# Two-layer preactivated convolution: first image's loads reordered, row transform one turn earlier, fillers in the column transform

**Profile.** One profiled execution on the slowest core, in us unless ns is written; L12 is line 12 of the kernel. 1 busy time (PEld: TensorE's weight loads), 2 busy tenths in 40 slices (PEclk: granted clock), 3 DMA queues, 4 the chain that ended last, 5 costly groups with the idle time before them and its releaser, 6 DMA issues.

```text
span 2560.9 us, 65376 instructions
## 1 busy us (share of the span) xinstructions
PE 2395.4 (94%) x27748; PEld 1942.5 (76%) x27748; DVE 1812.0 (71%) x3219; ACT 1263.3 (49%) x2194; POOL 720.1 (28%) x984
## 2 busy tenths in 40 slices
PE   1799999999999999999999999999999999999997
PEld 1498695977859688695978869688695977869686
DVE  2377676877768677686877768677686777768755
ACT  1256354554636456354654636456353554636344
POOL 3615123151320415123141420415122151330410
PEclk8799999999999999999999999999999999999989
DMA  9504517063360724518063360714517063360403
GB/s 258 181 19 134 132 53 213 8 174 85 96 170 14 208 45 117 149 47 219 14 183 70 106 159 18 215 35 125 141 56 209 6 179 81 95 171 14 120 1 67
DMA packets 221702, 280.77 MB, mean 110 GB/s; under 512 B 15589, under 2 KB 212709, under 8 KB 212965
## 3 DMA queue, kind: packets, MB, share of 16 engines
q1 hardware_dynamic: 219680, 275.05, 40.0%
q10 hardware_dynamic: 1732, 1.54, 0.2%
HBM read 209.42 MB, written 67.11 MB: 108 GB/s over the span
## 4 chain that ended last, share of the span: by engine, by line
PE 75%; DVE 16%; issue 3%; ACT 2%; SPq 2%; POOL 0%; DMA 0%; DVEq 0%; POOLq 0%; ACTq 0%
PE pw L1069 15%; PE pw L1048 13%; PE ps L971 9%; PE ps L1121 7%; DVE u L636 6%; PE ps L1027 6%; DVE s_x L622 6%; PE ps L977 5%; PE ps L1094 4%; PE ps L987 3%; PE pw L890 3%; PE pw L955 2%; PE pw L911 2%; PE pw L927 2%; DVE s_x L603 1%
## 5 line engine op out<-in xcount | busy, mean ns | idle before, releaser
L421 POOL TENSOR_TENSOR pairs<-s_x 128x504 f32<-128x504 f32 (+1 forms) x272 | 278.6, 1024 | 1025.8 <-DMA s_x<-in_x_dram 814.0
L1048 PE MATMUL pw<-fwd,xp 100*128 100x100 f32 x4096 | 548.1, 279 | 13.4 <-issue 7.0
L622 DVE COPY s_x<-pw 64x400 f32<-64x400 f32 x768 | 440.2, 573 | 131.8 <-PE pw L1048 122.6
L1048 PEld LDWEIGHTS pw<-fwd,xp 100*128 100x128 f32 x4096 | 513.8, 197 | 22.7 <-DVE s_x L622 10.1
L771 ACT COPY xp<-ps 100x512 f32<-100x512 f32 x512 | 298.1, 586 | 293.1 <-PE ps L1027 291.7
L1069 PE MATMUL pw<-wf,s_x 128*128 128x128 f32 x3200 | 394.9, 279 | 1.6
L1069 PEld LDWEIGHTS pw<-wf,s_x 128*128 128x128 f32 x3200 | 371.1, 192 | 4.9 <-issue 4.1
L806 ACT COPY u<-pw 128x512 f32<-128x512 f32 (+1 forms) x416 | 235.5, 570 | 255.6 <-PE pw L1069 255.6
L636 DVE TENSOR_TENSOR u<-ps,u 100x512 f16<-100x512 f32 x512 | 313.3, 683 | 47.4 <-ACT u L817 44.5
L1027 PE MATMUL ps<-ident,s_x 128*100 128x128 f32 x2048 | 322.8, 285 | 16.1 <-DVE s_x L603 15.6
L502 DVE BATCH_NORM_STATS2 st<-xr 128x6 f32<-128x512 f32 x512 | 318.1, 682 | 22.5 <-DMA xr<-in_x_dram 18.1
(11 more groups left out here) (83 smaller groups left out, 2347.9 us busy)
## 6 DMA issues: line engine op xcount, KB each, us to landing
xr<-in_x_dram SPq DMA_DIRECT2D x64, 1024.0 KB, 15.9
out_dram<-xr SPq DMA_DIRECT2D x64, 1024.0 KB, 10.0
s_x<-in_x_dram SPq DMA_DIRECT2D x496, 128.0 KB, 3.0
xp<-in_x_dram SPq DMA_DIRECT2D x128, 256.0 KB, 5.3
u<-in_x_dram SPq DMA_DIRECT2D x128, 256.0 KB, 5.1
wf<-in_p_w_dram SPq DMA_DIRECT2D x1, 3200.0 KB, 12.6
xr<-in_q_w_dram SPq DMA_DIRECT2D x1, 3200.0 KB, 19.6
s_x<-in_x_dram SPq DMA_DIRECT2D x16, 96.0 KB, 2.5
```

Source lines behind the costliest of these rows:

```text
L421: pool.tensor_tensor(two[:, :, 1:W - 1], dst[:, :, 0:W - 2], dst[:, :, 2:W], ALU.add).then_inc(pool_step, 1)
L622: ins = dve.tensor_copy(dst, src[:, v])
L1048: ins = pe.matmul(pw[(m // 2) % 2][:, m % 2, PX * j:PX * j + PX], px[m % 2][0:PX, P * j:P * j + P], fwd[0:PX, :], start=True, stop=True)
```

**Old kernel.**

| | us |
|---|---|
| time, median of 3 (lowest to highest) | 2562.92 (2558.23 to 2567.65) |
| profiled execution, its time / its span | 2562.65 / 2560.9 |
| TensorE matmul busy | 2395.4 (94%) |
| VectorE busy | 1812.0 (71%) |
| ScalarE busy | 1263.3 (49%) |
| GpSimd busy | 720.1 (28%) |
| mean granted TensorE clock | 0.969 |
| GpSimd's four weight additions of the prologue, L483 | 28.01, from 75.80 on |
| first convolution matmul of the first image (L971) | starts at 99.53 |

**Task.**

```python
def _L0_conv_ref(x, conv_w, conv_b, bias):
    w2d = jnp.broadcast_to(conv_w[..., None], conv_w.shape + (K,))
    conv_out = lax.conv_general_dilated(x, w2d, window_strides=(1, 1), padding=[(pad, pad), (pad, pad)], dimension_numbers=('NCHW', 'OIHW', 'NCHW'))
    conv_out = conv_out + conv_b[None, :, None, None]
    x_fft = jnp.fft.fftn(x, axes=(2, 3))[..., :TRUNC, :TRUNC]
    w_pad = jnp.pad(w2d, ((0, 0), (0, 0), (0, H - K), (0, W - K)))
    k_fft = jnp.fft.fftn(w_pad, axes=(2, 3))[..., :TRUNC, :TRUNC]
    out_fft = jnp.einsum('bcxy,kcxy->bkxy', x_fft, k_fft)
    out = jnp.fft.ifftn(out_fft, s=(H, W), axes=(2, 3)).real
    return out + conv_out + bias
...
    # layer 1: tiles of N x N with stride M_TILE
    Xre, Xim = _t2d(tiles, None, FWD_MATS, 1.0)
    Yre = jnp.einsum('blixy,oixy->bloxy', Xre, weight_re) - jnp.einsum('blixy,oixy->bloxy', Xim, weight_im)
    Yim = jnp.einsum('blixy,oixy->bloxy', Xre, weight_im) + jnp.einsum('blixy,oixy->bloxy', Xim, weight_re)
    ore, _ = _t2d(Yre, Yim, INV_MATS, 1.0 / N)
...
x = x + _L0_conv_ref(_gn(x), L0_conv_conv_w, L0_conv_conv_b, L0_conv_bias)
x = x + _L1_conv_ref(_gn(x), L1_conv_weight_re, L1_conv_weight_im)
```

**Modification.** In the first image alone the row pairs are loaded and box-summed in another order (`FIRST_ORDER`), and its last four channel loads are issued after the first four chunks of row pairs instead of after all 17. In every image the convolution waits for the boxes that a step needs, not for all nine of VectorE; `rows_dft` runs after steps 0, 2, 4 and 6, and its last transposes run ahead of the last step's waves. `keep_busy(6)` behind the convolution goes; the column transform is done one step at a time with a filler behind each, eight steps ahead of the first mean and eight behind the second, and with 2, 4 and 4 further fillers around them. Where there is no next image the fillers run alone. The addition of the bias row in `summed` reads PSUM instead of the copy.

```diff
--- before.py
+++ after.py
@@ -34,6 +34,7 @@
 KEPT = M_TILE * M_TILE
 SPEC_SCALE = 32.0
 
+FIRST_ORDER = [0] + [c for n in range(1, GCHUNKS // 2) for c in (n, n + GCHUNKS // 2 - 1)] + [GCHUNKS - 2, GCHUNKS - 1]
 BOX_ORDER = list(range(-(-SLOTS // GCHUNK), GCHUNKS)) + list(range(-(-SLOTS // GCHUNK)))
 
 
@@ -292,6 +293,10 @@
             image(LAST, 0, True)
             image(LAST, 1, False)
 
+        def box_order(it, u):
+
+            return BOX_ORDER if it or u else FIRST_ORDER
+
         block = ctx.enter_context(nc.Block())
 
 
@@ -329,8 +334,9 @@
                         sp.dma_start(xr[u][C * h:C * h + C, lr:lr + HALF // 2, :],
                                      x_v[it, u, :, HALF * h + lr:HALF * h + lr + HALF // 2, :]).then_inc(x_in[u][part], 16)
 
-            def row_pairs(it, u, first):
-                for n, chunk in enumerate(BOX_ORDER):
+            def row_pairs(it, u, first, part=range(GCHUNKS)):
+                for n in part:
+                    chunk = box_order(it, u)[n]
                     if not first and n == 0:
 
                         sp.wait_ge(t1_full, upto(it, u - 1, T1_ALL, T1_ALL))
@@ -348,8 +354,9 @@
 
             halves(0, 0)
             rows_of_channels(0, 0, range(0, XH_BUFS))
-            row_pairs(0, 0, True)
+            row_pairs(0, 0, True, range(4))
             rows_of_channels(0, 0, range(XH_BUFS, XH_CHUNKS))
+            row_pairs(0, 0, True, range(4, GCHUNKS))
             sp.dma_start(wf[:, :, :], p_w).then_inc(weight_in, 16)
             sp.dma_start(q_in, q_w).then_inc(weight_in, 16)
             rows_of_channels(0, 1, range(XH_CHUNKS))
@@ -376,23 +383,25 @@
 
 
         DVE_BOXES = 9
-        PAD_CHUNKS = (BOX_ORDER.index(0), BOX_ORDER.index(GCHUNKS - 1))
+
+        def pad_chunks(it, u):
+
+            return box_order(it, u).index(0), box_order(it, u).index(GCHUNKS - 1)
 
         def landed(it, u, n):
 
-            dmas = 1 if n == PAD_CHUNKS[1] else 2
-            return upto(it, u, 16 * dmas, 16 * dmas)
-
-        def steps_to(n):
-
-            return 2 * (n + 1) + sum(m <= n for m in PAD_CHUNKS) + max(0, n + 1 - DVE_BOXES)
-
-        BOX_STEPS = steps_to(GCHUNKS - 1)
+            return sum(16 if n == pad_chunks(0, image)[1] else 32 for image in range(it * U + u + 1))
+
+        def steps_to(it, u, n):
+
+            return 2 * (n + 1) + sum(m <= n for m in pad_chunks(it, u)) + max(0, n + 1 - DVE_BOXES)
+
+        BOX_STEPS = steps_to(0, 0, GCHUNKS - 1)
         POOL = BOX_STEPS + 7 + len(BANDS) - 1
 
-        def box_chunk(n):
-
-            chunk = BOX_ORDER[n]
+        def box_chunk(it, u, n):
+
+            chunk = box_order(it, u)[n]
             nb = min(GCHUNK, BLOCKS - GCHUNK * chunk)
             return s[:, GCHUNK * chunk:GCHUNK * chunk + nb, :], pairs[n % 2][:, 0:nb, :]
 
@@ -404,13 +413,13 @@
                 steps = 0
                 pool.wait_ge(norm_ready, upto(it, u, 2, 1))
                 for n in range(GCHUNKS):
-                    dst, two = box_chunk(n)
+                    dst, two = box_chunk(it, u, n)
                     nb = dst.shape[1]
                     if 2 <= n < DVE_BOXES + 2:
                         pool.wait_ge(box_dve, upto(it, u, DVE_BOXES, n - 1))
                     pool.wait_ge(s_in[n], landed(it, u, n))
-                    if n in PAD_CHUNKS:
-                        lo, row = (0, 0) if n == PAD_CHUNKS[0] else (C, BLOCKS - 1)
+                    if n in pad_chunks(it, u):
+                        lo, row = (0, 0) if n == pad_chunks(it, u)[0] else (C, BLOCKS - 1)
                         if steps:
                             pool.wait_ge(pool_step, upto(it, u, POOL, steps))
                         pool.tensor_tensor(s[lo:lo + C, row, :], sm[0][lo:lo + C, 9:10].to_broadcast([C, W]),
@@ -548,15 +557,15 @@
 
             def box(it, u, n):
 
-                dve.wait_ge(pool_step, upto(it, u, POOL, steps_to(n)))
-                dst, two = box_chunk(n)
+                dve.wait_ge(pool_step, upto(it, u, POOL, steps_to(it, u, n)))
+                dst, two = box_chunk(it, u, n)
                 dve.tensor_tensor(dst, dst, two, ALU.add).then_inc(box_dve, 1)
 
             def summed(it, u):
 
                 dve.wait_ge(z_full, upto(it, u, 1, 1))
                 link(dve.tensor_copy(z_t, wide[3][:, 0:4 * C]))
-                dve.tensor_tensor(z_t[0:1, 0:C], z_t[0:1, 0:C], brow[:, :], ALU.add).then_inc(z_done, 1)
+                dve.tensor_tensor(z_t[0:1, 0:C], wide[3][0:1, 0:C], brow[:, :], ALU.add).then_inc(z_done, 1)
 
             def low_part(it, u, q):
                 dve.wait_ge(hi_done, upto(it, u, 4, q + 1))
@@ -963,8 +972,9 @@
 
                     banks = [ps[2 * (j % 2) + par] for par in range(2)]
                     starts = [HALF // 2 * h + 4 * j for h in range(2)]
-                    needed = [BOX_ORDER.index(r // GCHUNK + more) for r in starts for more in range(2)]
-                    pe.wait_ge(pool_step, upto(it, u, POOL, steps_to(max(needed))))
+                    needed = max(box_order(it, u).index(r // GCHUNK + more) for r in starts for more in range(2))
+                    pe.wait_ge(box_dve, upto(it, u, DVE_BOXES, min(needed + 1, DVE_BOXES)))
+                    pe.wait_ge(pool_step, upto(it, u, POOL, steps_to(it, u, needed)))
                     for par in range(2):
                         for h in range(2):
                             r = starts[h] + par
@@ -993,29 +1003,32 @@
                 if it or u:
                     pe.wait_ge(in_done, upto(it, u, IN_ALL) - 2)
                 pe.wait_ge(norm_ready, upto(it, u, 2, 1))
-                pe.wait_ge(box_dve, upto(it, u, DVE_BOXES, DVE_BOXES))
-                after = {1: 0, 3: 1, 5: 2, 7: 3}
+                after = {0: 0, 2: 1, 4: 2, 6: 3}
                 taps_of(0)
                 coefficients(it, u, range(6, 8))
                 if it or u:
                     pe.wait_ge(in_done, upto(it, u, IN_ALL))
                 taps_of(1)
                 pe.wait_ge(ft_done, upto(it, u, 8, 8))
-                waves_of(0)
-                for j in range(1, CONV_STEPS):
-
+                for j in range(CONV_STEPS):
                     if j >= 2:
                         pe.wait_ge(conv_done, upto(it, u, CONV_FILLS, 2 * (j - 1)))
                         taps_of(j)
+                    if more and j == CONV_STEPS - 1:
+                        rows_dft_transposed(it, u + 1, range(3, 4))
                     waves_of(j)
                     if more and j in after:
                         q = after[j]
                         rows_dft(it, u + 1, q)
                         if q:
                             rows_dft_transposed(it, u + 1, range(q - 1, q))
-                if more:
-                    rows_dft_transposed(it, u + 1, range(3, 4))
-                    keep_busy(6, wide[1])
+
+            def columns_between(it, u, part, more):
+
+                for k in part:
+                    if more:
+                        columns_dft(it, u + 1, range(k, k + 1))
+                    keep_busy(1, wide[1])
 
             def tiles(it, u, k):
 
@@ -1125,17 +1138,14 @@
 
             def image(it, u, more):
                 convolve(it, u, more)
-
-                if more:
-                    columns_dft(it, u + 1, range(0, 2))
+                columns_between(it, u, range(0, TRUNC // 2), more)
+                keep_busy(2, wide[1])
                 pe.wait_ge(conv_done, upto(it, u, CONV_FILLS, CONV_FILLS))
                 mean(it, u, 1, 0)
-                if more:
-                    columns_dft(it, u + 1, range(2, 6))
+                keep_busy(4, wide[1])
                 mean(it, u, 1, 1)
-                if more:
-                    columns_dft(it, u + 1, range(6, TRUNC))
-                keep_busy(3, wide[1])
+                columns_between(it, u, range(TRUNC // 2, TRUNC), more)
+                keep_busy(4, wide[1])
                 pe.wait_ge(weight_done, 4)
                 pixels_and_spectra(it, u, 0, more)
                 products(it, u, 0, more)
```

**Forecast.** TensorE bounds the convolution stage; behind its last wave VectorE's statistics lead to the tiles. 2562.9 - 24 (prologue) - 1 (last image) + 28 (15 images at +1.9) = about 2566 us, shaded to 2563, range 2537 to 2586.

**Outcome.** The edit cost 0.95% of the run time.

| | before | after |
|---|---|---|
| time, median (lowest to highest), us | 2558.23 (2545.84 to 2567.65) | 2581.99 (2577.65 to 2589.10) |
| ratio, 95% interval | | 1.0095 (1.0057 to 1.0132) |
| span of the profiled execution, us | 2560.9 | 2580.1 |
| TensorE / VectorE / GpSimd busy, us | 2395.4 / 1812.0 / 720.1 | 2426.6 / 1814.1 / 718.4 |
| mean granted TensorE clock | 0.969 | 0.988 |

What follows compares the result with a forecast made beforehand.

Steps and rivals of the forecast that it cites:

- likeliest case: Whole kernel: 2563 us, no clear change; chance of staying within 0.5% 0.39, faster 0.33, slower 0.28.
- the last image: Last image, counted once: it may gain 1 us.
- Prologue, forecast -24 us: Before the first convolution, once: earlier channel loads 18 us and a cheaper bias addition 6 us, together -24 us.
- The loads: Prologue: the last four channel loads, sent after four row-pair chunks, land near 42 instead of 59.86, 18 us sooner.
- The bias addition: Prologue, L559: run early and reading PSUM, it should cost under 1 us instead of 6.91, 6 us more gained.
- The last wave delayed by 2.35 us an image by the moved row work: Convolution stage, 15 further images: moving the last row batch and transposes ahead of the last wave delays it about 2.35 us.
- The first mean 0.45 us sooner behind the wave: Behind the last wave, 15 further images: the first mean comes about 0.45 us sooner after the wave.
- 3.8 us more of fillers "somewhat over the hole": Behind the last wave: fillers grow from 9 to 26, 3.8 us more, somewhat over the hole left; not in the sum.
- A clock gain of up to 1.9 us an image around the tiles: Around the tiles: full clock instead of granted 0.68 is worth up to 1.9 us an image; not counted in the sum.

**Why the prediction was right in its range and wrong in its likeliest case.**

The forecast was 2563 us, no clear change, within 2537 to 2586; measured were 2582 us against 2558 before, inside the range and 0.95% slower. That it stayed inside is in part luck: an image became 2.93 us longer and not 1.9, and the prologue gave 4 us less, but the last image gave 6.5 us and not 1.

**The main cause.** In each image the change makes TensorE's work longer on both sides of the last wave. Ahead of it, the last row batch and two transposes lengthen a stage that TensorE bounds, by 2.48 us. Behind it, the statistics of the group norm need a fixed time (the last image, which has no columns, shows it: 3.26 us to the mean, 4.86 from the mean to the first tile). TensorE now takes 10.5 us there, with a wait of 0.57 us, sixteen columns and 26 fillers, so the mean comes 0.31 us later and the tiles start 5.81 us behind it instead of 4.99. Of these 3.61 us only 0.68 come back behind the first tile. Fillers beyond what the statistics need turned the gain into a loss: without six of them, 1.34 us of work an image, the kernel took 2547.4 us, 0.4% faster than before instead of 0.95% slower. An image became 2.3 us shorter.

**Why 1.34 us cost 2.3.** 0.44 us delayed the mean and 0.90 the tiles; from tile to product another 1.48 us were lost on the mean, and 0.5 us came back elsewhere in the image. Of the 1.48, 0.90 stand in every image and are VectorE's fourth gather of tiles, an SBUF-to-SBUF copy of 128x800. With the surplus it starts at 760.09, behind the start of GpSimd's last band of the normalised image (759.69, 2.79 us), takes 2.82 us instead of the usual 0.58, and TensorE waits 1.44 us for it. With six fillers fewer it starts 0.7 us ahead of the band and takes 0.68, and first tile to first product is 23.81 us instead of 24.71. The other 0.58 us are three images of the changed kernel in which the clock fell behind that wait (granted 0.81, then 0.50, at 446 to 454 us), which cost two of them 3.3 us each and the third 1.6. Twelve images had the same wait and kept the full clock.

The Trainium skill, "SBUF — State Buffer", section "SBUF: two separate sides", says that the pair of ports which VectorE and GpSimd share is an exclusive lock held for the whole instruction. By that rule, the trace agrees: in all seven traces, each of the 107 gathers that start while the band of 2.79 us runs ends 0.43 or 0.44 us behind the band, whether it takes 0.86 or 3.14 us. Such a gather waits for the band's end and is not slowed in proportion.

The kernel before had this delay too. Its fourth gather started inside the band in 14 of 16 images (at 765.41, where it took 3.13 us), with the lower clock at the tiles in each of them. In the two images that kept the full clock it started ahead of the band, took 0.78 us, and tile to product was 23.93 us instead of typically 25.7. So the change won back the clock and kept the late gather; with six fillers fewer it has neither loss. The 35 us are therefore what the six fillers cost in the changed kernel, late gather included, and not their own length.

**Prologue, forecast -24 us: right, mis-sized.** Measured -19.8. The loads were used 13.5 us sooner, not 18: they were issued from 35.83 on, behind 8 MB of other loads, the DMA engines' busy share stayed at 0.88 or more, and they landed at 46.4. The bias addition fell from 6.91 to 0.21 us, where 6 us were forecast. It is the operand: with that line alone changed it took 0.21 us although GpSimd was adding weights. With both operands in SBUF it had started at 82.89, 0.08 us behind the start of one of these weight additions, and ended 0.08 us behind its end. The same page of the Trainium skill, section "Who interferes with whom", states that a VectorE instruction with two SBUF inputs contends with a GpSimd instruction that reads SBUF, and that one with at most one SBUF input does not, outside the modes that use both port pairs; both cases of the addition are in these traces. With the prologue alone changed the kernel took 2540.0 us, ratio 0.9927 (0.9903 to 0.9951): the gain lasts to the end.

**The last wave delayed by 2.35 us an image by the moved row work: right.** Measured 2.48. With the early row batches and the old columns the kernel took 2568.8 us, 28.7 more than with the prologue alone changed, 1.9 an image.

**The first mean 0.45 us sooner behind the wave: wrong, the step that failed first.** It came 0.31 us later (4.38 to 4.69). The columns need ScalarE's copy of the last transposes, and these now stand directly ahead of the wave: TensorE waited 0.57 us for it, then ran eight columns and ten fillers, to 748.33, for a result that VectorE had had ready at 746.59. The prediction names the columns and the fillers and no such wait.

**3.8 us more of fillers "somewhat over the hole", priced at nothing: wrong, the largest term missed.** The overrun was named and left out of the sum. At the tiles alone it was 0.82 us against the kernel before and 0.90 against the run with six fillers fewer.

**A clock gain of up to 1.9 us an image around the tiles: right in kind.** In the stretch named the granted clock was 0.68 before and is 1.00, which is 2.4 GHz. The old order fell to the lower level (0.50, 1.2 GHz) in nearly every image: the first eight tile transpose records spread over 1.4 to 1.5 us in 14 of 16 images, against 0.76 to 0.78 in all 16 now. First tile to first product was typically 25.7 and is 24.7, so 1 us an image came back; the late gather kept the other 0.9. The last image gained 6.5 us, not 1: before, its stretch behind the wave had few fillers and ran at 0.50 from 2438 to 2446 us; now it holds 1.00.

What makes the clock fall stays open. With the row batches early and the old columns TensorE idled 1.36 us before the mean in each of the images 0 to 14, and the clock fell to 0.50 in all of them. With the new columns and the old batches it idled 1.15 to 1.20 us ahead of the train of columns and fillers in all of them, and the clock fell in the train in eight. In the kernel before it fell ahead of or at the first tiles in 13 of the images 0 to 14, although TensorE idled no longer than 0.4 us at a time between the last wave and the first tile; it had just run ten columns without a filler between them, and three fillers. The Trainium skill, "TensorE: Matmul & The Clock Gate", section "What's actually happening", describes the throttled clock as the default that activity releases. The traces agree in part: the clock fell behind idle stretches, but it also stayed at 0.50 for 15 us in which TensorE was recorded busy all the time.

**The parts do not add.** All with the new prologue: new columns without the early batches took 2659.4 us, the batches without the new columns 2568.8, both 2582.0, both with six fillers fewer 2547.4, neither 2540.0. In the slowest of these, five images ran the train of columns and fillers at half the clock ahead of the mean and the tiles, which then came 11 us behind the mean instead of 5.8; why it set in there and not in the others was not settled. Between 2547.4 and 2540.0, 2.7 us more in the convolution stage stand against 1.7 us less between tile and product in each image; the remaining 7 us were not tested further.

**What to carry to other kernels.**

Price a filler as work as soon as the sum of what TensorE runs in a latency hole exceeds the hole; first measure the hole (the last image, which has no columns, showed 3.26 + 4.86 us here), then count columns, waits and fillers into it. Moving useful work out of such a hole into a stage that TensorE bounds costs its full length, and fillers do not give it back unless the clock was being lost. Where VectorE copies SBUF to SBUF beside GpSimd, a shift of one microsecond can move a copy from before to behind a long GpSimd instruction: look at start times of both, not at their sums.

**What the hardware showed that I had not expected.**

- The same gather of 128x800 took 0.58, 0.68, 2.15, 2.82 or 3.13 us. The three long ones started while a GpSimd instruction of 2.79 us ran, and ended 0.43 or 0.44 us behind it. Their record shows no wait: the time looks like their own work.
- Six fillers of 0.22 us each in 15 to 16 images, about 21 us of TensorE time, were worth 35 us of the total, in part because they also moved a gather behind the start of that GpSimd instruction.
- TensorE ran the same pair of column step and filler in 0.44 us at a granted clock of 1.00 and in 0.86 us at 0.50, and it stayed at 0.50 for 15 us although it was recorded as busy all the time (754 to 769 us, in the run with the new columns and the old batches).
